# Pacing the indirect row scatters of a mixture-of-experts kernel by half steps of TensorE

### What does this kernel compute?

```python
# x: (16, 256, 256), cond: (16, 256); D=256, HS=512, HE=256, E=8 experts, K=2
def spikes(x, cond):
    c = cond[:, None, :] + cumsum(relu(x) * 0.001, axis=1)
    fl = floor(c)
    prev = concatenate([floor(cond)[:, None, :], fl[:, :-1, :]], axis=1)
    return (fl - prev) / 0.001

def moe(x, t):                                # 4096 tokens of 256 channels
    shared = silu(x @ w1) * (x @ w3) @ w2
    s = sigmoid(concat([x, t]) @ router_W)    # 8 scores a token
    topk_idx = top_k(s + router_bias, 2)
    gates = the two chosen s, divided by their sum
    y_e = gelu(x @ W1e[e]) @ W2e[e]           # for the two chosen experts e
    return (shared + sum(gates * y_e)) / 3

x = x + spikes(x, cond)
out = x + moe(x, cond)
```

### What was edited?

A pair of `scatter` of batches 2 and 3 and each call of `scatter_y` get a half step h of TensorE of their own to wait for: h // 2 is the step, odd h its down half. Two pairs share three half steps. Before, a pair of batch 2 waited for the half steps 6 to 13 and one of batch 3 for 20 to 27, and `scatter_y` waited only for its data. `scatter_y(3)` moves in between the pairs of batch 3. On TensorE the ranks of batch 1 move from ahead of an up product of group 2 to between its two halves; on VectorE the choice of batch 2 moves ahead of half of the comparisons of group 6, and one rounding of group 6 on ScalarE a place forward.

```diff
+            R_HALF = {2: (7, 8, 10, 11, 13, 14, 16, 17), 3: (21, 22, 24, 25, 27, 28, 30, 31)}
             def scatter(r, first=0, end=RT):
...
                     else:
-                        expert_step((3 if r == 2 else 10) + t // 2, t % 2 == 1)
+                        expert_step(R_HALF[r][t] // 2, R_HALF[r][t] % 2 == 1)
...
-            def scatter_y(s):
+            def scatter_y(s, h):
+                h = min(h, 2 * STEPS + 1)
+                expert_step(h // 2, h % 2 == 1)
                 pool.wait_ge(s_ey, s + 1)
...
             scatter(2)
-            scatter_y(0)
-            scatter_y(1)
+            scatter_y(0, 18)
+            scatter_y(1, 19)
             scatter(3, 0, 4)
-            scatter_y(2)
-            scatter(3, 4, RT)
-            for s in range(3, STEPS):
-                scatter_y(s)
+            scatter_y(2, 26)
+            scatter(3, 4, 6)
+            scatter_y(3, 29)
+            scatter(3, 6, RT)
+            for s in range(4, STEPS):
+                scatter_y(s, 33 + 3 * (s - 4) // 2)
...
+                    elif at == 6:
+                        round_up(6, 0)
                     elif at == 7:
-                        round_up(6, 0)
                         scores(2)
...
                 yield from front_over(6, 0)
+                yield from choose(2)
                 yield from front_over(6, 1)
-                yield from choose(2)
...
                 down(g, 0)
-                if g in (1, 2):
-                    ranks(g - 1)
+                if g == 1:
+                    ranks(0)
                 elif g == 3:
                     to_rows(4, 0)
-                up(g, 3)
+                if g == 2:
+                    up(2, 3, (0,))
+                    ranks(1)
+                    up(2, 3, (1,))
+                else:
+                    up(g, 3)
```

### What did one profiled run look like?

How to read it: one execution, slowest core, us unless ns; L and a number is a source line. 1 busy time by engine, 2 the same in 40 slices (tenths; PEclk the granted TensorE clock), 3 DMA queues, 4 the chain that set the end, 5 groups by cost and what they waited for, 6 DMA issues and landing times.

```text
span 398.1 us, 6990 instructions
## 1 busy us (share of the span) xinstructions
PE 330.3 (83%) x2012; PEld 296.6 (75%) x2012; DVE 218.1 (55%) x508; ACT 170.0 (43%) x285; POOL 153.4 (39%) x179
## 2 busy tenths in 40 slices
PE   0199999989996989398594049999999999999995
PEld 0078887868885979398483049999999987888884
DVE  5747779576939964278220013435444317886571
ACT  5635584564636635454230034656556532121110
POOL 3301026787560176506667733546454540000000
PEclk9998999889997999789886659999999999999999
DMA  7946074749781333424454333453542227986202
GB/s 244 297 149 160 21 160 125 189 149 268 159 259 27 80 121 110 144 55 130 137 161 145 120 92 108 126 152 115 159 144 69 82 81 243 374 281 184 82 26 79
DMA packets 35778, 57.79 MB, mean 145 GB/s; under 512 B 7200, under 2 KB 22560, under 8 KB 35744
## 3 DMA queue, kind: packets, MB, share of 16 engines
q1 hardware_dynamic: 26624, 30.02, 25.5%
q0 software_dynamic: 9120, 27.34, 22.7%
HBM read 33.14 MB, written 24.20 MB: 144 GB/s over the span
## 4 chain that ended last, share of the span: by engine, by line
PE 55%; another core or an unknown queue 17%; DVE 8%; issue 6%; DMA 6%; ACT 5%; POOL 2%; SPq 0%; POOLq 0%; DVEq 0%; ACTq 0%
PE ps L1168 12%; PE ps L1170 12%; PE ps L1169 12%; PE ps_d L1195 9%; DMA w_lo<-w_all 2%; PE ps L1324 2%; PE ps_r L1212 2%; PE ps_d L1324 2%; POOL y_rows L419 2%; DMA base<-w_all 2%; PE ps L1368 2%; DVE works L1086 2%; PE ps_d L1368 2%; DMA xg<-y_rows 1%
## 5 line engine op out<-in xcount | busy, mean ns | idle before, releaser
L1168 PE MATMUL ps<-w_hi,parts 128*128 x288 | 91.8, 319 | 32.4 <-ACT works L664 23.7
L410 POOL DMA_INDIRECT x_slots<-base,slot_i x64 | 66.2, 1035 | 65.4 <-issue 39.9
L1169 PE MATMUL ps<-w_hi,parts 128*128 x288 | 85.2, 296 | 1.3 <-issue 1.3
L1168 PEld LDWEIGHTS ps<-w_hi,parts 128*128 128x128 f32 x288 | 58.6, 203 | 35.9 <-issue 35.8
L1170 PE MATMUL ps<-w_lo,parts 128*128 x288 | 85.0, 295 | 0.0
L1168 PE MATMUL ps<-x_hi,w_hi 128*128 128x512 f32 x128 | 55.9, 437 | 5.9 <-DMA w_lo<-w_all 5.9
L1169 PEld LDWEIGHTS ps<-w_hi,parts 128*128 128x128 f32 x288 | 58.8, 204 | 1.7 <-issue 1.7
L1170 PEld LDWEIGHTS ps<-w_lo,parts 128*128 128x128 f32 x288 | 58.6, 204 | 0.5 <-issue 0.5
L1195 PE MATMUL ps_d<-w_down,works 128*128 128x256 f32 x240 | 55.8, 380 | 0.6 <-DVE works L1086 0.6
L1169 PE MATMUL ps<-x_hi,w_lo 128*128 128x512 f32 x128 | 53.2, 415 | 0.0
L540 ACT ACTIVATE works<-ps 128x512 f32<-128x512 f32 x32 | 19.1, 597 | 79.6 <-PE ps L1170 73.6
(11 more groups left out here) (132 smaller groups left out, 499.2 us busy)
## 6 DMA issues: line engine op xcount, KB each, us to landing
xg<-x_slots SPq DMA_DIRECT2D x72, 129.0 KB
w_lo<-w_all POOLq DMA_DIRECT2D x10, 512.0 KB, 6.0
front<-y_rows SPq DMA_DIRECT2D x9, 512.0 KB, 5.4
x<-x_t SPq DMA_DIRECT2D x16, 256.0 KB, 3.1
xg<-w_all POOLq DMA_DIRECT2D x8, 512.0 KB, 6.5
out<-base SPq DMA_DIRECT2D x16, 256.0 KB, 2.9
xg<-y_rows SPq DMA_DIRECT2D x7, 512.0 KB, 4.6
base<-w_all SPq DMA_DIRECT2D x2, 512.0 KB, 6.6
```

Source lines behind the costliest of these rows:

```text
L410: nc.gpsimd.indirect_dma_start(x_slots, bass.IndirectOffsetOnAxis(ap=slot_i[:, k, r * RT + t:r * RT + t + 1], axis=0), base[:, rows_at(g) ...
L1168: nc.tensor.matmul(out, x_hi, w_hi, start=start, stop=False, skip_group_check=True)
L1169: nc.tensor.matmul(out, x_lo, w_hi, start=False, stop=False, skip_group_check=True)
```

### How fast was the old version?

| | |
|---|---|
| time, median of 3 runs | 401.02 us (396.36 to 1111.71) |
| the profiled execution | 399.83 us, span 398.1 us, mean granted clock 0.925 |
| TensorE busy | 330.3 us (83%) |
| VectorE, ScalarE, GpSimd busy | 218.1, 170.0, 153.4 us |
| DMA moved | 57.79 MB, mean 145 GB/s |
| indirect scatters of token rows (L410) | 64, 1035 ns each |
| indirect scatters of result rows (L419) | 72, 968 and 985 ns each |
| chain of waits: TensorE; "another core or an unknown queue"; VectorE | 55%; 17%; 8% of the span |

### What happened to the run time?

The kernel now needs 5.6% less time.

| | before | after |
|---|---|---|
| time, median | 396.37 us (10 runs, 392.83 to 1168.17) | 374.22 us (10 runs, 370.65 to 376.90) |
| ratio | | 0.9435, 95% interval 0.9385 to 0.9486 |
| profiled execution, span | 398.1 us | 373.9 us |
| TensorE busy | 330.3 us (83%) | 322.2 us (86%) |
| "another core or an unknown queue" in the chain of waits | 17% | 7% |

The kernel became 5.6% faster.

The account below looks back on a forecast made before the run. The prediction took TensorE to set the pace of the expert steps, stalled by GpSimd's scatter bursts; some 20 us of idle time and about 1 us from ranks gave 401 - 21 = 380 us, range 361 to 399.

Parts of the forecast that it names:

- What binds the stretch: Expert steps, 160 to 240 us: TensorE sets the pace but idles 34.0 us where GpSimd scatters back to back; some 20 return.
- all of the idle time back with the clock held: Best outcome for 160 to 240 us: all 34.0 us of TensorE's idle time regained, clock held, giving about 362 us.
- the backlog: Expert steps before the change: ten result pairs waiting on GpSimd, which ran on through TensorE's stall.
- What the stops are: ScalarE's waits of 5.94 and 13.50 us before gelus: read as fetches or transfers held up behind a burst of scattered rows.
- That the pace hangs on TensorE: GpSimd's paced scatters: when TensorE stops, GpSimd stops and the rows drain; a pair needs 2.54 of 2.9 us.
- The way to the other side: Steps 16 to 36: GpSimd still nearly back to back, stops spread there, 12 us more, 413 us; slower given 0.10.
- the likeliest case: Whole kernel: some 20 us of idle time back and about 1 us from ranks, 401 - 21 = 380 us.
- the early gain: TensorE between 160 and 240 us: some 20 of its 34.0 us idle come back.
- About 1 us from the ranks: Ranks that TensorE no longer waits for: about 1 us gained.

### Why the prediction of 380 us held, and which of its steps did not

**The main cause.** The time fell from 396.37 to 374.22 us because the longest runs of indirect DMAs that GpSimd issues back to back were cut from 20 to mostly 4, with one of ten at the end. Behind the first few of such a run, semaphore updates that TensorE makes reach the engines that wait for them late, ScalarE above all: before the change one came 24.16 us after the end of its matmul, where an undisturbed gelu starts 0.04 us behind its product. With the pacing alone, ranks and choice in their old places, the kernel took 376.61 us; with the moves alone 393.85. That the run makes the signals late shows in the kernel before with 1.2 us of other GpSimd work behind each result pair of steps 3 to 15, order and waits untouched: while pairs stood apart, step 13 came 20.2 us sooner and no stop of ScalarE had an unnamed releaser; where the pauses ended, a run of 18 followed, the stops came back (21.2 us), and the time was that of the kernel before (ratio 0.9935).

**What binds the stretch: right.** The prediction saw TensorE idle 34.0 us between 160 and 240, while GpSimd scattered back to back, and expected 20 of them back. After the change 11.6 us are idle, so 22.4 came back, and the granted clock from 200 to 240 rose from 0.67 to 1.00. Its time for all of the idle time back with the clock held, about 362 us, holds some 4 us for the clock that no term gives: 401 - 34.0 - 1 is 366. And the backlog that it put at ten result pairs was nine, with one pair of token rows ahead, a run of 20 indirect DMAs.

**What the stops are: wrong.** It read them as fetches or transfers held up behind a burst of scattered rows. With a quarter of each result row's bytes the DMA share of that stretch fell from 0.41 to 0.25 and the stops stayed, 25.5 us against 25.2; with a quarter of the rows they were 25.9. What is late is TensorE's signal, by the trace's records of the semaphores: ScalarE's gelu started 0.03 us after the new value showed, so it was not held up by anything of its own. That the expected gain held in spite of this step is luck in part: both readings ask for shorter runs.

The Trainium skill, Perfetto Trace Analysis, "Summary: the profiler window per engine type", says that a TensorE bar ends at an estimate and that the way of its semaphore update to the others is not in the bar; the trace agrees, as the bar of the product's last matmul ended at 209.34 and the new value of its semaphore showed at 233.50.

**That the pace hangs on TensorE: right, for some 12 to 14 of the 22 us.** The prediction held that GpSimd, made to wait for TensorE's half steps, stops when TensorE does. With one half step a pair, a pace that GpSimd can't keep, and all else as in the change, the kernel still took 382.44 us where the one before took 396.15 on the same chip: a late signal also holds up GpSimd, and so ends a run after six. The other 8 to 11 us are the looser pace of two pairs in three half steps. It doesn't space the pairs evenly: two pairs go out as four indirect DMAs in 4.8 us, and then comes the gap.

**The way to the other side: it came true beside the gain.** The prediction named as a risk that the stops spread into the stretch without any, for 12 us more. They did: from step 13 to step 35 a step takes 4.27 us in place of 3.72, 12.2 us in all. The sum of the likeliest case had no such term, and came out near because its gain was also too small: two errors that offset each other, which is luck. In the profiled executions step 13 ended 42.7 us sooner (4.9 of them already at step 0, which is within what equal kernels differ there), then 12.2 were given back up to step 35 and 6.3 behind it, where ten more indirect DMAs without a gap stop ScalarE for 7.71 us; 42.7 - 12.2 - 6.3 = 24.2 us. The mis-sized term is the early gain, 20 us: from the end of step 0 to that of step 13 the gain measured 37.8. The term was taken from TensorE's idle time from 160 to 240 and gave nothing for the lower clock there (0.86 and 0.67 before, 1.00 after); by the busy times of the two halves, 27.42 and 18.56 us, that is worth 27.42 x 0.14 + 18.56 x 0.33 = 9.9 us more, an estimate. The rest was not taken apart.

**About 1 us from the ranks.** The earlier ranks and choice alone gave a ratio of 0.9965 (0.9929 to 1.0001): the size fits, and it is not clear of no difference.

**What stays open.** What in the chip holds the signals up was not found. The runs rule out bytes and pieces of the result rows; they don't separate GpSimd's issue from the completion signals of each indirect DMA, since every run kept both. It may be more than signals: in the run of 20 before the change SyncE's register moves took 0.70 us each, and the last of four transposes on TensorE started 2.10 us after the third (218.72, 220.82) with nothing to wait for that the profile shows. That the matmul itself ended so late is not the case, although the ends of TensorE's bars are modelled: TensorE ran the first twelve matmuls of a down product behind it, from 215.31 to 218.23, before its signal showed at 233.50. That nothing but the run length mattered in the batches' own scatters (rather than the results') was not tried by itself, nor was the new place of one result pair among them.

### What carries over to other kernels?

When an engine stands still for a releaser that the profile can't name, compare the end of the instruction that should release it with the start of the one that waits, and look at what GpSimd issues in between. Indirect DMAs from GpSimd are better spread over the steps than worked off as a backlog: in these kernels pairs that started 3.9 us apart stopped nobody, runs of four cost about half a microsecond a step, and the run of twenty 25 us. A pace has to work the backlog off before the end, or the run only moves: with pauses for a while the run came 57 us later, with 21 us of stops, and here the last ten cost 7.71 us again.

### What did the runs show of the hardware?

- A semaphore update of TensorE arrived up to 24.16 us late while GpSimd issued 20 indirect DMAs back to back; outside such runs a gelu started 0.04 us behind its product. The updates came in the order in which they were made, while a signal of ScalarE to VectorE in the same run took 0.02 us.
- SyncE is slowed as well: in the run of 20 before the change, its register moves took 0.70 us each from 217 to 232 us, where half of all others take 0.03 us or less by the trace's records. Its last stores of padding into the slots were issued about 3 us apart.
- An indirect scatter of 128 rows takes 0.97 us of GpSimd, of 32 rows 0.86 us. The Trainium skill, DMA: Bandwidth & Descriptors, "Anatomy of one DMA — SWDGE (gpsimd) path", says that many descriptors can be made before their number costs; the trace agrees, 0.11 us for three quarters of the rows.
- With 1.2 us of other work on GpSimd behind each pair the signals were on time again: the up product's gelu started 0.04 us behind it in all but two of the steps from 218 to 262 us.
